# Householder step of a graph kernel: the vector v on VectorE, row head and row body as two products, tau taken into the row sum

## The chip, the cores and the metric

The kernel runs on the 8 cores of one Trainium2 chip. Each core takes 16 of the 128 batch entries; the eigenvector computation, which does not depend on the batch, is done by every core for itself. The metric is device microseconds of the slowest core, as a median of several runs. One execution was profiled, and all rows below come from its slowest core, core 3.

## The reference, cut to what matters

Two graph layers follow each other. The first needs the eigenvectors U of a normalised Laplacian of the 128x128 adjacency matrix, and the change touches only how they are found.

```python
def _L0_gnn_ref(features, A, W1, b1, W2, b2):
    deg = jnp.sum(A, axis=0) + jnp.sum(A, axis=1) - jnp.diagonal(A)
    d_inv_sqrt = jnp.where(deg > 0, jax.lax.rsqrt(deg), 0.0)
    L = jnp.diag(deg) - A
    L_norm = d_inv_sqrt[:, None] * L * d_inv_sqrt[None, :]
    _, U = jnp.linalg.eigh(L_norm)
    agg = jnp.einsum('mn,bnd->bmd', U.T, features)
    h = jax.nn.relu(agg @ W1 + b1)
    out = h @ W2 + b2
    return jnp.einsum('nm,bmd->bnd', U, out)

h = jnp.maximum(_layernorm(x, axis=-1), 0.0)
x = x + _L0_gnn_ref(h, adj, ...)
h = jnp.maximum(_layernorm(x, axis=-1), 0.0)
x = x + _L1_gnn_ref(h, adj, ...)   # two dense graph layers, then LSTMs over windows of 1 to 4 rows
```

## The kernel before, in words

The eigenvectors are found by reducing the matrix to tridiagonal form with Householder reflections (a loop of 126 steps, k = 0 to 125), counting eigenvalues with Sturm pivots on a grid, and refining. The loop runs from 10 to 291 us of the profiled span; Laplacian setup is ahead of it, bisection, refinement, the two layers and the LSTMs behind it. The loop is what the change edits.

There is no scheduler. Each engine has its own instruction list, written out by hand, and runs it in that order; between engines (and between dependent instructions of one engine) stand waits on counting semaphores. What is written first on an engine holds up what is written behind it.

Step k works on the trailing matrix A (columns w = k+1 and up, so N - w = 127 - k columns) and a column x, whose Householder vector v is to be applied:

- TensorE, function of the loop at L873: when x is ready it multiplies x, broadcast, with an identity that has x itself as its last column (`ident_x`, L877). This gives every partition the row x[w:N] and, in the last column, |x| squared, all in bank 0. Behind `a_ready` (A of the step before is final) come the column A·x into bank 2 (L884, one column) and the row x·A into bank 1 (L885), and behind `v_ready` the row v·A into bank 3 (L890). Between these stand multiplications of constants (`keep_warm`, L824) whose results nobody reads; `warm_plan` (L62) sets their columns: from step 60 on two of 512 behind the row, one of 256 behind x·A and two of 512 behind v·A. All of these products are recorded under L821.
- ScalarE, L613 to L633: `sigma` = root of |x| squared (L617), copy of the row and |x| squared to SBUF (`x_row`, L618), `neg_e2` (L621), `inv_below` (L623, a mask column over sigma), `y_scaled` (L626), `pab` (L628), the row times tau (L630), `p_betas` (L632).
- VectorE, L1312 to L1343: `beta` (sigma with alpha's sign), `inv_sigma` (L1320), `den` = alpha·beta + |x| squared, alpha + beta written back into the row (L1323), `tau` = 1/den (L1325), `q_col`, the row sum `m_col` of (x·A)·x_row (L1331, two instructions: the pass and a read of its accumulator), the next x, `k_col`, B, `tu`, the new A, and one `reciprocal` of the Sturm grid (`grid_step`, L1248). Scalar-tensor-tensor operations are recorded under the helper line L1154.
- GpSimd, L455 to L471: v (L459, written to a column of V), `ab` (L461), `tx` = v·tau (L464); then the grid row of Sturm pivots (`grid_row`: L446, L448), every fourth and fifth step a batch of diagonal entries (`diag_batch`: L429, L430, L434), and in steps 12 to 39 one of four operations that build a mask (`mask_level`: L414 to L421).

The grid rows ping-pong: GpSimd's row j needs VectorE's reciprocal of row j - 1, and the reverse. VectorE takes the reciprocal of row k - 5 at the end of step k, and GpSimd makes row k - 5 behind `tx` of step k.

From step 40 to 67 TensorE also turns one block of LSTM weights per step, steps 20 to 35 add one statistics instruction per step on VectorE, and some steps in between carry other small setup work (`setup_tensor`, `setup_act`, `setup_dve`).

## Time and profile before

| what | us |
|---|---|
| median of 3 runs | 553.22 (551.52 to 554.55) |
| the profiled execution | 552.14 |
| its span, core 3 | 550.4 |
| spans of the 8 cores | 547.2 to 550.4 |
| VectorE busy | 471.3 (86%) |
| TensorE matmul busy | 454.6 (83%) |
| ScalarE busy | 329.9 (60%) |
| GpSimd busy | 223.0 (41%) |

The profiled execution is 1.08 us under the median of the runs; its span leaves 1.74 us of it outside. In the page's view of 40 slices, TensorE, which includes the constant products, stands at 9 tenths through nearly the whole loop, and so does VectorE. The page's chain of work that ended last runs 57% on VectorE, 25% on TensorE and 10% on ScalarE. Busy shares don't say which of these sets the length of a step, so the rows of single steps are read further down: there start times matter, as instructions of one engine overlap their neighbours' ends.

### The profile page before, as it was taken

The numbers are of one execution on the slowest core, as the hardware profiler recorded it, in microseconds if no ns is written. First come the engines' busy times: TensorE is split into PE (matmuls) and PEld (weight loads), VectorE is DVE, ScalarE is ACT, GpSimd is POOL, SyncE is SP. The second block draws the span as 40 slices with busy tenths as digits, with TensorE's granted clock in tenths as the row PEclk, the third lists the DMA queues.
The fourth block names the chain that finished last, engine by engine and source line by source line (L and its number), as shares of the span: only waits on it lengthen the run. The fifth ranks groups of instructions, "written<-read, shape, count | busy, mean of one in ns | idle before, by whom it ended". The sixth has DMA issues, their size and how long they took to land.

```text
span 550.4 us, 11100 instructions; the slowest of 8 cores (547.2 to 550.4 us)
## 1 busy us (share of the span) xinstructions
PE 454.6 (83%) x2591; PEld 278.9 (51%) x2591; DVE 471.3 (86%) x2884; ACT 329.9 (60%) x1369; POOL 223.0 (41%) x835
## 2 busy tenths in 40 slices
PE   8899998899999999999994620773058999999996
PEld 4555555566666565555662520363014766445564
DVE  5899999999999999999998999997996572876665
ACT  3787776677777777777772417756001256776653
POOL 4467776776677777777875100000004000000000
PEclk9999999999999999999997775756559999999999
DMA  5400000000000000000000000000000000000002
GB/s 133 124 1 2 2 1 3 0 2 2 1 2 2 1 2 2 1 3 2 2 1 2 1 0 1 2 1 1 1 1 2 0 1 0 1 0 2 1 0 76
DMA packets 6105, 5.24 MB, mean 10 GB/s; under 512 B 244, under 2 KB 5016, under 8 KB 6040
## 3 DMA queue, kind: packets, MB, share of 16 engines
...
q14 instruction: 45, 0.37, 0.2%
...
## 4 chain that ended last, share of the span: by engine, by line
DVE 57%; PE 25%; ACT 10%; issue 4%; DMA 2%; SPq 1%; POOL 0%; DVEq 0%; ACTq 0%; POOLq 0%
PE bank L821 25%; DVE work L1154 21%; DVE step_cols L1154 12%; DVE grid_recip L1248 3%; ACT step_cols L626 3%; ACT step_cols L623 3%; DVE ident_x_odd L1154 2%; DVE work L1331 2%; DMA staged<-in_L_gnn_Whh_dram 2%; DVE work L1325 2%; DVE work L1320 2%; DVE work L1417 1%; DVE work L1419 1%; DVE work L1475 1%; ACT normal_turned L702 1%
## 5 line engine op out<-in xcount | busy, mean ns | idle before, releaser
L821 PE MATMUL bank<-ones,warm_weights 128*128 128x512 f16 (+2 forms) x734 | 212.0, 364 | 22.4 <-DVE work L1154 21.3
L821 PE MATMUL bank<-work 128*128 128x1 f32 (+46 forms) x672 | 127.4, 284 | 11.5 <-DVE work L1154 3.3
L821 PEld LDWEIGHTS bank<-work 128*128 128x128 f32 x672 | 95.7, 190 | 75.6 <-DVE work L1154 39.5
L821 PEld LDWEIGHTS bank<-ones,warm_weights 128*128 128x128 f16 x734 | 82.7, 127 | 38.5 <-issue 27.6
L1154 DVE SCALAR_TENSOR_TENSOR work<-work 128x10 f32<-128x10 f32 (+6 forms) x421 | 88.2, 247 | 11.0 <-ACT work L799 10.5
L623 ACT ACTIVATE step_cols<-below,work 128x1 f32<-128x1 f32 x126 | 37.2, 295 | 35.2 <-DVE work L1320 35.2
L626 ACT ACTIVATE step_cols<-bank,ident_tiny,step_cols 128x1 f32<-128x1 f32 x126 | 44.5, 353 | 12.3 <-ACT step_cols L623 0.8
L821 PE MATMUL bank<-H,split_weights 128*128 128x256 f16 (+2 forms) x198 | 47.6, 396 | 0.0
L790 ACT ACTIVATE work<-bank,bias_cols,sign_tmp 128x256 f32<-128x256 f32 (+2 forms) x66 | 37.0, 632 | 14.2 <-PE bank L821 14.0
L446 POOL TENSOR_SCALAR grid_next_part<-grid_recip,work 128x16 f32<-128x16 f32 x120 | 43.2, 360 | 0.1
L630 ACT ACTIVATE normal_turned<-work 128x126 f32<-128x126 f32 (+62 forms) x126 | 42.8, 340 | 0.0
L459 POOL TENSOR_SCALAR work<-ident,work 128x1 f32<-128x1 f32 x63 | 23.0, 366 | 42.9 <-DVE work L1154 42.8
L1154 DVE SCALAR_TENSOR_TENSOR work<-normal_turned,step_cols,work 128x126 f32<-128x126 f32 (+62 forms) x126 | 36.3, 288 | 4.5
L617 ACT ACTIVATE step_cols<-bank 128x1 f32<-128x1 f32 x126 | 21.6, 171 | 26.3 <-PE bank L821 25.9
L459 POOL TENSOR_SCALAR work<-ident,work,ident_x_odd 128x1 f32<-128x1 f32 x63 | 23.0, 366 | 31.7 <-DVE work L1154 30.5
L464 POOL TENSOR_SCALAR late_cols<-work 128x1 f32<-128x1 f32 x126 | 34.4, 273 | 0.4 <-issue 0.4
L461 POOL TENSOR_SCALAR late_cols<-work 128x1 f32<-128x1 f32 x126 | 34.6, 274 | 0.0
L1154 DVE SCALAR_TENSOR_TENSOR work<-bank,late_cols,work 128x126 f32<-128x126 f32 (+62 forms) x126 | 34.3, 272 | 0.0
L632 ACT ACTIVATE p_betas<-bank,work 128x1 f32<-128x1 f32 x126 | 32.8, 260 | 0.7 <-DVE ident_x_odd L1154 0.4
L628 ACT ACTIVATE step_cols<-bank,late_cols 128x1 f32<-128x1 f32 x126 | 33.1, 263 | 0.0
L821 PEld LDWEIGHTS bank<-H,split_weights 128*128 128x128 f16 x198 | 20.6, 105 | 23.0 <-issue 1.0
L821 PEld LDWEIGHTS bank<-ident_x_odd,work 128*128 128x128 f32 x126 | 18.7, 188 | 25.8 <-DVE work L1154 25.8
...
## 6 DMA issues: line engine op xcount, KB each, us to landing
...
bias_rows<-in_L_gnn_b_dram SPq DMA_DIRECT2D x2, 0.5 KB
bias_rows<-in_L_gnn_bg_dram SPq DMA_DIRECT2D x2, 0.5 KB
bias_rows<-in_L_gnn_bih_dram SPq DMA_DIRECT2D x1, 8.0 KB
```

The costliest lines, as they stand in the source:

```text
L446: then_pool(pool.tensor_scalar(grid_next_part[:, :], grid_recip[:, :], neg_e2[:, j - 1:j], d_row[:, j:j + 1], ALU.mult, ALU.add))
L459: pool.tensor_scalar(V[:, k:k + 1], ident[:, w:w + 1], beta, x_cols[k % 2], ALU.mult, ALU.add).then_inc(v_ready, 1)
L461: pool.tensor_scalar(ab, A[:, w:w + 1], beta, None, ALU.mult).then_inc(ab_ready, 1)
L464: pool.tensor_scalar(tx, V[:, k:k + 1], tau, None, ALU.mult).then_inc(tx_ready, 1)
L623: A_.activation(inv_below, below[:, w:w + 1], ACT.Copy, scale=inv_sigmas[:, k:k + 1]).then_inc(inv_below_ready, 1)
L626: A_.activation(y_scaled, bank[2][:, 0:1], ACT.Identity, bias=ident_tiny[:, w + 1:w + 2], scale=inv_below).then_inc(x_parts, 1)
L628: A_.activation(pab, bank[2][:, 0:1], ACT.Identity, bias=ab).then_inc(tu_parts, 1)
L630: A_.activation(x_row_tau[:, w + 1:N], x_row[:, w + 1:N], ACT.Copy, scale=taus[:, k:k + 1]).then_inc(update_parts, 1)
L632: A_.activation(p_betas[:, k:k + 1], bank[1][:, w:w + 1], ACT.Copy, scale=betas[:, k:k + 1]).then_inc(p_beta_ready, 1)
L790: A_.activation(unit(gate_slot[a][gi], z), unit(bank[4 * a + gi], z), GATE_FUNC[gi], bias=bias_cols[:, c:c + 1], scale=1.0 if p == 1 else ...
L821: return T.matmul(dst, lhsT, rhs, start=kw.get("start", True), stop=kw.get("stop", True))
L1154: return D.scalar_tensor_tensor(dst, in0, scalar, in1, op0, op1)
```

## The change

Four things change in the loop, and a few follow from them.

1. The row product is split. TensorE first makes a two-column product (alpha and |x| squared, the "head", bank 6, `head_psum`), then the rest of the row (bank 0, `row_psum`) without those columns. ScalarE takes sigma from the head, copies the two columns to a small tile (`heads`), and then copies the rest of the row. The setup products that used bank 6 go to bank 5, and the weight blocks use two banks in turn, not three. `warm_plan` is as it was.
2. v goes to VectorE, behind `den`; the sum alpha + beta goes to GpSimd, where v was.
3. The row sum is scaled by tau as it is made (`tau_m`), so tau no longer enters `q_col`; in its place stands `x_below` = x·inv_below. `k_col` becomes `tau_k` with `beta_tau` = beta·tau, a new instruction between the row sum and the next x; `tu` multiplies v, not tx. The row sum, the scaled row on ScalarE and `tx` now wait for all four of: x·A, alpha + beta, the copied row, tau (`sum_parts`).
4. On VectorE the reciprocal of sigma stands ahead of beta, and `grid_step` stands between `tu` and the new A and treats row k - 6. On GpSimd `diag_batch` is in three parts, ahead of `grid_row`, which still makes row k - 5.

The core of the diff:

```diff
             def grid_step(k):
-                j = k - GRID_LAG
+                j = k - 1 - GRID_LAG
...
 # GpSimd
                 gp.wait_ge(beta_ready, k + 1)
-                pool.tensor_scalar(V[:, k:k + 1], ident[:, w:w + 1], beta, x_cols[k % 2], ALU.mult, ALU.add).then_inc(v_ready, 1)
+                pool.tensor_tensor(x_rows[k % 2][:, w:w + 1], alpha, beta, ALU.add).then_inc(sum_parts, 1)
                 gp.wait_ge(a_ready, k + 1)
                 pool.tensor_scalar(ab, A[:, w:w + 1], beta, None, ALU.mult).then_inc(ab_ready, 1)
-                gp.wait_ge(tau_ready, k + 1)
                 gp.wait_ge(v_ready, k + 1)
+                gp.wait_ge(sum_parts, 4 * (k + 1))
                 pool.tensor_scalar(tx, V[:, k:k + 1], tau, None, ALU.mult).then_inc(tx_ready, 1)
+                batch, part = divmod(k - DIAG_BATCH, DIAG_BATCH)
+                if batch >= 0 and part < 3:
+                    diag_batch(part, batch * DIAG_BATCH, DIAG_BATCH, batch)
                 if k >= GRID_LAG:
                     grid_row(k - GRID_LAG)
...
 # ScalarE
-                act.wait_ge(row_psum, k + 1)
+                act.wait_ge(head_psum, k + 1)
                 if k < STEPS:
-                    A_.activation(sigma, bank[0][:, N:N + 1], ACT.Sqrt).then_inc(norm_ready, 1)
-                A_.copy(x_row[:, w:N + 1], bank[0][:, w:N + 1]).then_inc(row_copied, 1)
+                    A_.activation(sigma, bank[6][:, 1:2], ACT.Sqrt).then_inc(norm_ready, 1)
+                A_.copy(head, bank[6][:, 0:2]).then_inc(head_copied, 1)
...
+                act.wait_ge(row_psum, k + 1)
+                A_.copy(x_row[:, w + 1:N], bank[0][:, w + 1:N]).then_inc(sum_parts, 1)
...
 # TensorE
-                mm(bank[0][:, w:N + 1], x_col.to_broadcast([N, N]), ident_x[:, w:N + 1]).then_inc(row_psum, 1)
+                mm(bank[6][:, 0:2], x_col.to_broadcast([N, N]), ident_x[:, w:N + 1:N - w]).then_inc(head_psum, 1)
+                if k < STEPS:
+                    mm(bank[0][:, w + 1:N], x_col.to_broadcast([N, N]), ident_x[:, w + 1:N]).then_inc(row_psum, 1)
...
 # VectorE
-                dve.wait_ge(row_copied, k + 1)
+                dve.wait_ge(norm_ready, k + 1)
+                D.reciprocal(inv_sigma, sigma).then_inc(inv_sigma_ready, 1)
+                dve.wait_ge(head_copied, k + 1)
                 stt(beta.bitcast(I32), alpha.bitcast(I32), SIGN_BIT, sigma.bitcast(I32),
                     ALU.bitwise_and, ALU.bitwise_or).then_inc(beta_ready, 1)
-                D.reciprocal(inv_sigma, sigma).then_inc(inv_sigma_ready, 1)
                 dve.wait_ge(beta_ready, k + 1)
-                den_done = ops(stt(den, alpha, beta, norm2, ALU.mult, ALU.add))
-                D.tensor_tensor(alpha, alpha, beta, ALU.add).then_inc(sum_parts, 1)
-                after(den_done)
-                D.reciprocal(tau, den).then_inc(tau_ready, 1)
+                stt(den, alpha, beta, norm2, ALU.mult, ALU.add).then_inc(den_ready, 1)
+                stt(V[:, k:k + 1], ident[:, w:w + 1], beta, x_cols[k % 2], ALU.mult, ALU.add).then_inc(v_ready, 1)
+                dve.wait_ge(den_ready, k + 1)
+                D.reciprocal(tau, den).then_inc(sum_parts, 1)
...
-                stt(q_col, x_cols[k % 2], tau, inv_below, ALU.mult, ALU.mult).then_inc(x_parts, 1)
-                dve.wait_ge(sum_parts, 2 * (k + 1))
-                D.tensor_tensor_reduce(scratch[:, w:N], p_rowx[:, w:N], x_row[:, w:N], 1.0, 0.0,
-                                       ALU.mult, ALU.add, m_col).then_inc(x_parts, 1)
+                D.tensor_tensor(x_below, x_cols[k % 2], inv_below, ALU.mult).then_inc(x_parts, 1)
+                dve.wait_ge(sum_parts, 4 * (k + 1))
+                D.tensor_tensor_reduce(scratch[:, w:N], p_rowx[:, w:N], x_row[:, w:N], tau, 0.0,
+                                       ALU.mult, ALU.add, tau_m).then_inc(x_parts, 1)
+                D.tensor_tensor(beta_tau, beta, tau, ALU.mult).then_inc(av_parts, 1)
                 dve.wait_ge(x_parts, 3 * (k + 1))
-                stt(x_cols[(k + 1) % 2], q_col, m_col, y_scaled, ALU.mult, ALU.subtract).then_inc(x_ready, 1)
+                stt(x_cols[(k + 1) % 2], x_below, tau_m, y_scaled, ALU.mult, ALU.subtract).then_inc(x_ready, 1)
...
-                stt(tu, tx, k_col, pab, ALU.mult, ALU.subtract).then_inc(update_parts, 1)
+                stt(tu, V[:, k:k + 1], tau_k, pab, ALU.mult, ALU.subtract).then_inc(update_parts, 1)
+                grid_step(k)
                 dve.wait_ge(update_parts, 3 * (k + 1))
                 stt(A[:, w + 1:N], x_row_tau[:, w + 1:N], tu, B[:, w + 1:N], ALU.mult, ALU.subtract).then_inc(a_ready, 1)
-                grid_step(k)
```

On TensorE, one step around k = 72 before, from the row product that waits for x to the second pair of constant products:

```order
L821 MATMUL bank<-ident_x_odd 128x55 [waits x_ready]
L821 MATMUL bank<-ones,warm_weights 128x512 x2
L821 MATMUL bank<-ident_x_odd,work 128x1 [waits p_beta_ready,a_ready]
L821 MATMUL bank<-work,ident_x_odd 128x54
L821 MATMUL bank<-ones,warm_weights 128x256
L821 MATMUL bank<-work 128x54 [waits v_ready]
L821 MATMUL bank<-ones,warm_weights 128x512 x2
```

The same stretch of a step with the change:

```order
L832 MATMUL bank<-work 128x2 [waits x_ready]
L832 MATMUL bank<-work 128x54
L832 MATMUL bank<-ones,warm_weights 128x512 x2
L832 MATMUL bank<-work 128x1 [waits p_beta_ready,a_ready]
L832 MATMUL bank<-work 128x55
L832 MATMUL bank<-ones,warm_weights 128x256
L832 MATMUL bank<-work 128x55 [waits v_ready]
L832 MATMUL bank<-ones,warm_weights 128x512 x2
```

One product of two columns has come in at the front; everything else, the constant products among it, stands where it stood.

On GpSimd, one step of the later loop before, without a part of `diag_batch`. L459 is v, L461 `ab`, L464 `tx`, L446 and L448 the grid row:

```order
L459 TENSOR_SCALAR work<-ident,work 128x1 [waits beta_ready]
L461 TENSOR_SCALAR late_cols<-work 128x1 [waits a_ready]
L464 TENSOR_SCALAR late_cols<-work 128x1 [waits v_ready,tau_ready]
L446 TENSOR_SCALAR grid_next_part<-grid_recip,work 128x16 [waits grid_recip_ready,diag_ready]
L448 TENSOR_TENSOR grid_pivots<-grid_next_part,grid 128x16 [waits pool_step]
```

And with the change, in a step that has one part of the batch (L434). L467 is alpha + beta, L469 `ab`, L472 `tx`, L453 and L455 the grid row:

```order
L467 TENSOR_TENSOR work<-head_cols,work 128x1 [waits beta_ready]
L469 TENSOR_SCALAR late_cols<-work 128x1 [waits a_ready]
L472 TENSOR_SCALAR late_cols<-work 128x1 [waits sum_parts,v_ready]
L434 TENSOR_TENSOR m_parts<-tau_ms,dens 128x4 [waits p_beta_ready]
L453 TENSOR_SCALAR grid_next_part<-grid_recip,work 128x16 [waits grid_recip_ready,diag_ready]
L455 TENSOR_TENSOR grid_pivots<-grid_next_part,grid 128x16 [waits pool_step]
```

The first place holds the sum and no longer v, and `tx` waits for more; the wait of L453 reads the same, but the reciprocal that it asks for is now the one that VectorE takes in this same step, behind `tu`.

On VectorE, the middle of a step with the change, from the reciprocal of sigma (L1333) to the new A; `dens` is den, the row without a wait is v, L1346 the row sum, L1348 `beta_tau`:

```order
L1333 RECIPROCAL work<-step_cols 128x1 [waits norm_ready]
L1168 SCALAR_TENSOR_TENSOR work<-head_cols,step_cols 128x1 [waits head_copied]
L1168 SCALAR_TENSOR_TENSOR dens<-head_cols,work 128x1 [waits beta_ready]
L1168 SCALAR_TENSOR_TENSOR work<-ident,work 128x1
L1341 RECIPROCAL work<-dens 128x1 [waits den_ready]
L1344 TENSOR_TENSOR step_cols<-work,step_cols 128x1 [waits inv_below_ready]
L1346 ISA work,tau_ms<-bank,work 128x55 [waits sum_parts]
L1346 ISA tau_ms 128x1
L1348 TENSOR_TENSOR beta_tau<-work 128x1
L1168 SCALAR_TENSOR_TENSOR ident_x_odd<-step_cols,tau_ms 128x1 [waits x_parts]
```

v takes the place of the sum, `beta_tau` is one instruction more, and the reciprocal of the grid has left the place between the new A and this stretch.

## Rows read from the trace of the kernel before

**Rows 1.** Windows of L617, one per step: stretch, length, busy, count, granted clock.

```profile
9.90:38.50 28.60, 1.96 (x12) 1.00 0.37 97
38.50:117.20 78.70, 5.49 (x32) 1.00 0.01 2
117.20:179.30 62.10, 4.82 (x28) 1.00 0.01 2
179.30:289.10 109.80, 9.13 (x53) 1.00 0.01 2
```

**Rows 2.** Timeline of one step (k = 73): start us, duration us, engine, line, operation.

```profile
181.75 0.38 PE L821 MATMUL bank<-ident_x_odd,work 128*128 128x1 f32 x2
181.78 0.13 DVE L1154 SCALAR_TENSOR_TENSOR work<-work,step_cols 128x1 int32<-128x1 int32 x1
181.83 0.16 DVE L1320 RECIPROCAL work<-step_cols 128x1 f32<-128x1 f32 x1
181.95 0.22 DVE L1154 SCALAR_TENSOR_TENSOR step_cols<-work 128x1 f32<-128x1 f32 x1
181.99 0.41 PE L821 MATMUL bank<-work,ident_x_odd 128*128 128x54 f32 x2
182.02 0.29 ACT L623 ACTIVATE step_cols<-below,work 128x1 f32<-128x1 f32 x1 [0.23 <-DVE work L1320]
182.03 0.37 POOL L459 TENSOR_SCALAR work<-ident,work,ident_x_odd 128x1 f32<-128x1 f32 x1 [0.24 <-DVE work L1154]
182.09 0.15 DVE L1323 TENSOR_TENSOR work<-work 128x1 f32<-128x1 f32 x1
...
182.20 0.16 DVE L1325 RECIPROCAL work<-step_cols 128x1 f32<-128x1 f32 x1
182.24 0.27 PE L821 MATMUL bank<-ones,warm_weights 128*128 128x256 f16 x1
182.37 0.27 POOL L461 TENSOR_SCALAR late_cols<-work 128x1 f32<-128x1 f32 x1
182.41 0.35 ACT L626 ACTIVATE step_cols<-bank,ident_tiny,step_cols 128x1 f32<-128x1 f32 x1
182.45 0.43 PE L821 MATMUL bank<-work 128*128 128x54 f32 x2
182.56 0.21 DVE L1331 CUSTOM_DVE_ANT_0 work<-bank,work 128x54 f32<-128x54 f32 x1
...
182.71 0.60 PE L821 MATMUL bank<-ones,warm_weights 128*128 128x512 f16 x2
182.81 0.22 DVE L1154 SCALAR_TENSOR_TENSOR work<-step_cols,m_row 128x1 f32<-128x1 f32 x1
182.88 0.38 POOL L446 TENSOR_SCALAR grid_next_part<-grid_recip,work 128x16 f32<-128x16 f32 x1
183.07 0.26 DVE L1154 SCALAR_TENSOR_TENSOR work<-bank,late_cols,work 128x53 f32<-128x53 f32 x1
183.14 0.36 PE L821 MATMUL bank<-work 128*128 128x54 f32 x2
183.25 0.21 DVE L1154 SCALAR_TENSOR_TENSOR step_cols<-late_cols,step_cols 128x1 f32<-128x1 f32 x1
183.34 0.60 PE L821 MATMUL bank<-ones,warm_weights 128*128 128x512 f16 x2
183.35 0.22 POOL L448 TENSOR_TENSOR grid_pivots<-grid_next_part,grid 128x16 f32<-128x16 f32 x1
183.50 0.29 DVE L1154 SCALAR_TENSOR_TENSOR work<-normal_turned,step_cols,work 128x53 f32<-128x53 f32 x1
183.54 0.17 ACT L617 ACTIVATE step_cols<-bank 128x1 f32<-128x1 f32 x1 [0.22 <-PE bank L821]
...
183.71 0.24 DVE L1248 RECIPROCAL grid_recip<-grid_pivots 128x16 f32<-128x16 f32 x1
```

**Rows 3.** Groups on GpSimd: line, operation, shapes, count, busy us, mean ns, idle before.

```profile
L418 POOL TENSOR_SCALAR_AFFINE_SELECT level_masks<-level_masks 128x64 f32<-128x64 f32 x7 | 2.5, 359 | 0.0
```

98 lines of the change are left out of this document (53 added, 45 removed).

## The prediction

> **What bounds the kernel now.** I read the length of the loop's steps first, then one step in order of start times, since the busy shares alone can't tell which chain closes a step. L617 runs once per step, so its windows give mean steps: 2.38 us for steps 0 to 11, 2.46 for 12 to 43, 2.22 for 44 to 71 and 2.07 for 72 to 124 [rows 1]. That is 279 us of 550; the rest of the kernel is not edited. The granted clock is 1.00 in all four windows.
>
> The step shown takes about 2.09 us (beta to the next beta), and the reader should see in it that four chains are nearly equal [rows 2]:
>
> - VectorE itself. From beta (181.78) to the next x (182.81) 1.03 us, from x to the new A (183.50) 0.69, then the grid reciprocal (183.71), 0.16 behind which the next beta starts. It is hardly ever idle.
> - The loop over x: x at 182.81, its row product, sigma at 183.54 (0.73 later). Then beta waits for the copied row and for the grid reciprocal, which come at about the same time.
> - The loop through `y_scaled`: L1320 at 181.83, `inv_below` at 182.02, `y_scaled` at 182.41 (0.39 later), its end at 182.76, x at 182.81. This ends together with the row sum (182.56, 0.21, and the read of its accumulator).
> - TensorE. Its starts give what each product occupies: column 0.24 (181.75 to 181.99), x·A 0.25, v·A 0.26 (182.45 to 182.71), two constant products 0.43 (182.71 to 183.14), the row 0.20 (183.14 to 183.34), again 0.43, and the one of 256 columns 0.11, a quarter of those two. The sum is 1.92 of 2.09 us. The row at 183.14 starts where the constant products end, and not where x ends (183.03): TensorE is a bound or within 0.1 us of it.
>
> **The change, part by part.**
>
> *The two chains that get shorter.* Sigma comes from the head alone. A narrow product does not come much sooner than one of 54 columns, since loads and latency make up most of the 0.73; I take 0.70 here, and some 0.1 less only where rows are wide. The reciprocal of sigma starts right behind sigma (0.17 and 0.05 of semaphore time), no longer behind beta. Then from rows [rows 2]: reciprocal to `inv_below` 0.19, to `y_scaled` 0.39, to x 0.40. The loop over x is 0.70 + 0.22 + 0.19 + 0.39 + 0.40 = 1.90 us. On VectorE `x_below` no longer waits for tau, so the row sum follows tau directly (0.22 behind tau, where it was 0.36): 0.14 less. v behind den costs nothing of its own: the sum alpha + beta stood in that place, at 182.09, 0.14 behind den whose duration is 0.22, and tau waited for den in any case. `beta_tau` stands where VectorE waits for the accumulator. The grid reciprocal fills part of the 0.25 between `tu` (183.25) and A (183.50), where VectorE waited; I take 0.03 of delay for A and 0.16 less behind it. VectorE's own chain comes to about 1.85 us. If nothing else held the step, 0.2 us times 126, some 25 us, would be won.
>
> *The head on TensorE, which takes that back.* It is a ninth product, with its own weights. Nearest rows: 0.20 where the weights are loaded behind a constant product, as the row's are, and 0.25 where two such products follow each other. The row now follows the head at once, so the two take 0.43 to 0.50 where one took 0.20: 0.23 to 0.30 more. Against that, in a step that TensorE bounds, the column and v·A no longer wait for their inputs, so that their weights too are loaded ahead: 0.20 instead of 0.24 and 0.26. That gives 1.92 + 0.23 - 0.10 = 2.05 at the low end and 1.92 + 0.30 = 2.22 at the high end, with no wait at all. I take 2.08, near the low end, because the row's own 0.20 shows that a hidden load is what this engine does. That is as long as the step was. The products shrink with the row, as they did before.
>
> The Trainium skill (TensorE: Matmul & The Clock Gate, "Back-to-back issue gap") states about 81 ns per sustained matmul of 128 columns with its weight load. The rows show 0.20 us for a product in f32, recorded as two passes, so 0.10 a pass; by the page two products more would be 0.16 apiece and the gain about 0.04 us a step, 2 us over the late steps, larger. No row here shows so short a spacing.
>
> *The wait that GpSimd gets.* The grid row's wait is for a reciprocal that VectorE now takes in the same step, behind `tu`, which waits for `tx` from GpSimd. Behind the waiting L446 stand alpha + beta, `ab` and `tx` of the next step; the row sum waits for the first, B for the last. Alpha + beta has no row: below it is L448, also with two inputs and 16 columns, 0.22, above it v, 0.37. GpSimd starts an instruction that waits for nothing 0.03 ahead of the end of the one before (L459 at 182.03, 0.37 long, L461 at 182.37), and I take 0.18, near the first. The loop is then: alpha + beta 0.18, `ab` 0.24, `tx` (a form like `ab`) 0.27 and 0.05, B to `tu` 0.18, `tu` to the reciprocal 0.14 as from den to its follower, its duration 0.24 and the 0.12 that GpSimd needs behind VectorE (beta ends at 181.91, L459 starts at 182.03), L446 to L448 0.47, and L448 0.18: 2.07 us [rows 2]. With full durations in place of the overlapped ones it is 2.17, with the addition as dear as v was, 2.23. The parts of `diag_batch` lie in the 0.7 us (0.05 + 0.18 + 0.14 + 0.24 + 0.12) in which GpSimd now waits and cost nothing; if that cover were gone, 0.2 us in three steps of four. The masks don't lie there: they stand behind the grid row, so in steps 12 to 39 each adds its full time to this loop. The affine select takes 0.36 us in the mean [rows 3]; two of the four kinds are selects and two are memsets, which I put at half, so about 0.27 in the mean; rows are wider there too. The loop is then 2.07 + 0.27 + 0.1 for the wider rows = 2.44 against 2.46.
>
> *The sum*, by stage, against the profiled execution's 552.14 us:
>
> - Steps 0 to 11: wide rows make the head and the shorter chain worth most, against TensorE with only one constant product behind the row. 0.08 us less, 12 times: 1.0 less (0 to 3).
> - Steps 12 to 43: GpSimd's loop with masks, and the last four steps without them; 0.03 less, 32 times: 1.0 less (from 2 more to 4 less).
> - Steps 44 to 59: behind the row stand 512 and 128 columns, 0.16 less than later, so TensorE has room. The step goes from 2.22 to about 2.10: 16 times 0.12, 1.9 less. Steps 60 to 71 have full constant products and one turned block each: no gain. Together 1.9 less (0 to 4).
> - Steps 72 to 124: TensorE 2.08 and GpSimd 2.07 in the step shown against its 2.09, all shrinking alike. 0.5 less; the range is 3 less to 5 more.
> - Behind the loop: one batch part and one grid reciprocal come later, 0.4 more.
>
> In sum 4.0 less, 548.1 in the profiled execution's terms. The median of the runs stands 1.08 above that execution, so 549.2 us.
>
> **The rivals.**
>
> - *Forecast, chance 0.40:* TensorE and GpSimd's loop catch the step about where it was; 547 to 550 us, little of the 25 us is left.
> - *TensorE packs the head for nothing, 0.15:* if a product takes 0.16 to 0.18 when its input is there, TensorE's sum falls to about 1.95 and the loop over x sets the step: 0.1 us over some 100 steps, and 543 us or a little less. For it: only the row shows the hidden case, and it is one product between two constant ones. Against: two products in a row take 0.25 in the rows. By the Trainium skill's 81 ns (same page and section) this would be the result.
> - *No difference, 0.26:* the early stages win 2 and the late ones lose it; 551 to 555 us. That includes the case that the change does not do what it says: sigma comes no sooner because the head's latency is that of the row, and GpSimd's chain delays the row sum by what tau no longer does.
> - *Slower, 0.19, one mechanism:* GpSimd's new loop closes the step. It decides as soon as alpha + beta takes more than about 0.2 us, since the loop is at 2.07 against a step of 2.09. At 2.17 it costs 0.1 us over 53 late and some 30 early steps, less the 3 us won elsewhere: about 558 us. For it: every one of its parts is in series. Against: the starts on GpSimd overlap by 0.03 us a piece. The Trainium skill (GPSIMD Engine Reference, "Engine selection") gives elementwise work with two inputs to VectorE and calls GpSimd about twice as slow; here v on GpSimd took 0.37 against 0.22 for such an operation on VectorE, and a two-input addition of one column is in no row.
>
> **How the numbers follow.** The likeliest case gives 549.2. The range of 542 to 557.5 takes in the packed head, all of no difference, and most of the slower case. About 0.5% (2.8 us) is what a measurement of this kernel can tell from no change. Faster by more than that: most of the forecast and the packed head, 0.50. Within: 0.32. Slower: 0.18.
>
> **What the profile after would show.** Right: sigma to x 1.2 us (the 0.22, 0.19, 0.39 and 0.40 above), where it was 1.36 (2.09 less 0.73); the column product starting where constant products end in late steps, no longer where A ends; L446's counterpart starting only behind the grid reciprocal; steps 44 to 59 near 2.1 us, steps 72 and up near 2.07; the masks' steps near 2.4. Wrong: late steps under 2.0 us (the head is cheaper than its rows say), or over 2.12 with the row sum released by GpSimd (the slower case) or by TensorE. A lower granted clock in the loop would upset all of it; the rows give no reason, as TensorE does more and not less.

## The result: slower, and the profile after

The changed kernel takes 568.75 us in the median of four runs (563.88 to 573.17), the kernel before beside it 553.88. The ratio is 1.0203, with a 95% interval of 1.0123 to 1.0283. In some executions (here 571.28 and 573.17) the cores of a die run for a while at a lower granted clock; such executions are left out of the ratios, and below I compare kernels by the length of their loop, as a median over the eight cores, which a few such cores hardly move. The profiled execution took 563.88 us; its spans are 555.0 to 558.2 us on seven cores and 562.2 on core 7, the slowest. The median of the eight is 556.7, before 548.8: 7.9 us more.

The windows of L626 (sigma, once per step) on core 4 of the changed kernel, with the columns of [rows 1]:

```profile
9.80:38.00 28.20, 1.97 (x12) 1.00 0.33 87
38.00:120.80 82.80, 5.49 (x32) 1.00 0.01 2
120.80:183.00 62.20, 4.89 (x28) 1.00 0.01 2
183.00:296.10 113.10, 9.07 (x53) 1.00 0.01 2
```

From the starts of sigma on every core, the medians are:

| steps | before | after | difference | predicted |
|---|---|---|---|---|
| 0 to 11 | 28.6 | 28.6 | +0.1 | -1.0 |
| 12 to 43 | 78.6 | 82.8 | +4.1 | -1.0 |
| 44 to 71 | 62.0 | 62.1 | +0.1 | -1.9 |
| 72 to 124 | 109.6 | 113.1 | +3.4 | -0.5 |
| loop | 278.9 | 286.7 | +7.9 | -4.4 |

So the loop is all of it. The page after, its busy times and the chain of work that ended last (by engine), and three groups (busy and mean ns, then idle before with the releaser):

```profile
PE 470.3 (84%) x2843; PEld 310.4 (55%) x2843; DVE 469.4 (84%) x3010; ACT 348.2 (62%) x1495; POOL 204.0 (36%) x867
...
PE 41%; DVE 35%; POOL 11%; issue 5%; ACT 4%; DMA 2%; SPq 1%; POOLq 0%; DVEq 0%
...
L453 POOL TENSOR_SCALAR grid_next_part<-grid_recip,work 128x16 f32<-128x16 f32 x120 | 43.5, 363 | 86.2 <-DVE grid_recip L1262 86.2
L1346 DVE CUSTOM_DVE_ANT_0 work<-bank,work 128x127 f32<-128x127 f32 (+62 forms) x126 | 35.8, 284 | 23.3 <-POOL work L467 17.7
L639 ACT ACTIVATE step_cols<-bank,late_cols 128x1 f32<-128x1 f32 x126 | 32.9, 261 | 31.6 <-POOL late_cols L469 30.3
```

GpSimd, the least busy engine (204 us), now stands in the chain with 11%. Its grid row waits 86 us for VectorE's reciprocal, and VectorE's row sum waits 18 us for GpSimd's sum alpha + beta: they wait for each other in turn. VectorE is 2 us less busy than before in a longer loop. The waits between 12 and 301 us (total, times, longest) say how often:

```profile
POOL grid_next_part L453 <- DVE grid_recip L1262: 85.7, 119, 1.0
...
DVE work L1346 <- POOL work L467: 17.7, 75, 0.9
```

One late step of the changed kernel from the timeline of core 7 (start, duration; idle before in brackets), to be laid beside [rows 2]:

```profile
226.35 0.53 PE L832 MATMUL bank<-work 128*128 128x1 f32 x4
...
226.60 0.22 POOL L455 TENSOR_TENSOR grid_pivots<-grid_next_part,grid 128x16 f32<-128x16 f32 x1
226.67 0.17 DVE L1344 TENSOR_TENSOR step_cols<-work,step_cols 128x1 f32<-128x1 f32 x1
...
226.78 0.19 POOL L467 TENSOR_TENSOR work<-head_cols,work 128x1 f32<-128x1 f32 x1
...
227.01 0.26 DVE L1346 CUSTOM_DVE_ANT_0 work<-bank,work 128x37 f32<-128x37 f32 x1 [0.17 <-POOL work L467]
...
227.20 0.28 POOL L472 TENSOR_SCALAR late_cols<-work 128x1 f32<-128x1 f32 x1
...
227.31 0.22 DVE L1168 SCALAR_TENSOR_TENSOR ident_x_odd<-step_cols,tau_ms 128x1 f32<-128x1 f32 x1
...
227.57 0.25 DVE L1168 SCALAR_TENSOR_TENSOR work<-bank,late_cols,work 128x36 f32<-128x36 f32 x1
...
227.58 0.63 PE L832 MATMUL bank<-ident_x_odd 128*128 128x2 f32 x4
...
227.74 0.21 DVE L1168 SCALAR_TENSOR_TENSOR step_cols<-work,step_cols 128x1 f32<-128x1 f32 x1
227.86 0.25 DVE L1262 RECIPROCAL grid_recip<-grid_pivots 128x16 f32<-128x16 f32 x1
...
228.05 0.60 PE L832 MATMUL bank<-ones,warm_weights 128*128 128x512 f16 x2
...
228.29 0.37 POOL L453 TENSOR_SCALAR grid_next_part<-grid_recip,work 128x16 f32<-128x16 f32 x1 [0.65 <-DVE grid_recip L1262]
...
228.49 0.28 PE L832 MATMUL bank<-ident_x_odd,work 128*128 128x1 f32 x2
...
228.63 0.39 PE L832 MATMUL bank<-work,ident_x_odd 128*128 128x36 f32 x2
...
228.74 0.22 POOL L455 TENSOR_TENSOR grid_pivots<-grid_next_part,grid 128x16 f32<-128x16 f32 x1
```

The loop closes through both engines: grid row (226.60), alpha + beta 0.18 later, the row sum 0.23, x 0.30, `tu` 0.43, the grid reciprocal 0.12, GpSimd's start behind it 0.43 (0.25 of duration and 0.18 of waking up), its second instruction 0.45. That is 2.14 us, the step. Without GpSimd the row sum could have started about 0.1 earlier: `x_below` starts at 226.67, but the column and x·A, recorded as one row from 226.35, end at 226.88.

### The profile page after: what moved, and what is told of

Its sections match the earlier page's. It is cut to its first block, busy times and chain, and to the rows that moved or that the text cites. A ratio compares the mean times of both kernels' runs of the same rounds, so it can differ in the third digit from the quotient of the medians.

```text
span 562.2 us, 11762 instructions; the slowest of 8 cores (555.0 to 562.2 us)
## 1 busy us (share of the span) xinstructions
PE 470.3 (84%) x2843; PEld 310.4 (55%) x2843; DVE 469.4 (84%) x3010; ACT 348.2 (62%) x1495; POOL 204.0 (36%) x867
## 4 chain that ended last, share of the span: by engine, by line
PE 41%; DVE 35%; POOL 11%; issue 5%; ACT 4%; DMA 2%; SPq 1%; POOLq 0%; DVEq 0%
PE bank L832 40%; DVE work L1168 11%; POOL grid_next_part L453 4%; DVE work L1346 4%; DVE step_cols L1168 4%; POOL grid_pivots L455 3%; DVE grid_recip L1262 2%; POOL work L467 2%; DMA staged<-in_L_gnn_Whh_dram 2%; DVE work L1434 1%; DVE work L1436 1%; DVE beta_tau L1348 1%; DVE work L1492 1%; DVE ident_x_odd L1168 1%; ACT normal_turned L713 1%
## 5 line engine op out<-in xcount | busy, mean ns | idle before, releaser
L832 PEld LDWEIGHTS bank<-work 128*128 128x128 f32 x798 | 112.6, 192 | 53.5 <-DVE work L1168 42.1
L832 PE MATMUL bank<-work 128*128 128x2 f32 (+40 forms) x798 | 131.4, 269 | 8.2 <-DVE work L1168 4.4
L453 POOL TENSOR_SCALAR grid_next_part<-grid_recip,work 128x16 f32<-128x16 f32 x120 | 43.5, 363 | 86.2 <-DVE grid_recip L1262 86.2
L1346 DVE CUSTOM_DVE_ANT_0 work<-bank,work 128x127 f32<-128x127 f32 (+62 forms) x126 | 35.8, 284 | 23.3 <-POOL work L467 17.7
L832 PEld LDWEIGHTS bank<-ident_x_odd 128*128 128x128 f32 x252 | 33.4, 190 | 26.1 <-DVE ident_x_odd L1168 25.8
L832 PE MATMUL bank<-ident_x_odd 128*128 128x2 f32 x252 | 41.5, 275 | 1.6 <-DVE ident_x_odd L1168 1.4
L472 POOL TENSOR_SCALAR late_cols<-work 128x1 f32<-128x1 f32 x126 | 35.8, 284 | 2.3 <-PE bank L832 2.1
L469 POOL TENSOR_SCALAR late_cols<-work 128x1 f32<-128x1 f32 x126 | 35.7, 283 | 0.0
L1168 DVE SCALAR_TENSOR_TENSOR dens<-head_cols,work 128x1 f32<-128x1 f32 x126 | 28.6, 227 | 4.4
L626 ACT ACTIVATE step_cols<-bank 128x1 f32<-128x1 f32 x126 | 21.6, 172 | 17.0 <-PE bank L832 7.5
```

The lines of the kernel that those rows point to most:

```text
L453: then_pool(pool.tensor_scalar(grid_next_part[:, :], grid_recip[:, :], neg_e2[:, j - 1:j], d_row[:, j:j + 1], ALU.mult, ALU.add))
L469: pool.tensor_scalar(ab, A[:, w:w + 1], beta, None, ALU.mult).then_inc(ab_ready, 1)
L472: pool.tensor_scalar(tx, V[:, k:k + 1], tau, None, ALU.mult).then_inc(tx_ready, 1)
L832: return T.matmul(dst, lhsT, rhs, start=kw.get("start", True), stop=kw.get("stop", True))
L1168: return D.scalar_tensor_tensor(dst, in0, scalar, in1, op0, op1)
L1346: D.tensor_tensor_reduce(scratch[:, w:N], p_rowx[:, w:N], x_row[:, w:N], tau, 0.0, ALU.mult, ALU.add, tau_m).then_inc(x_parts, 1)
```

## The experiments

In this table, of each kernel the loop (125 steps), its part from 12 to 43, the mean step from 72 to 99, and the ratio of times to the kernel before with its interval, all in us but the ratio. "Parts" are those of the change; "R" is the reciprocal of sigma ahead of beta, which belongs to part 4.

| run | what it is | loop | 12-43 | step 72-99 | ratio |
|---|---|---|---|---|---|
| before | | 278.9 | 78.6 | 2.09 | 1 |
| after_again | parts 1 to 4 | 286.6 | 82.7 | 2.17 | 1.020 [1.008, 1.033] |
| e1_grid | after, reciprocal of the grid as before | 284.1 | 76.5 | 2.21 | - |
| e2_mask | after, masks ahead of the grid row | 278.0 | 75.6 | 2.15 | - |
| e3_scale | before, row sum scaled by a column | 284.1 | 79.1 | 2.15 | 1.009 [1.004, 1.013] |
| e4_warm | after, 512 constant columns less | - | 82.8 | - | 1.073 [1.067, 1.078] |
| e5_order | parts 1, 2, 3 and R | 274.5 | 75.9 | 2.08 | 0.994 [0.988, 1.000] |
| e6_joined | after without the split product | 285.7 | 82.7 | 2.15 | 1.010 [1.006, 1.015] |
| e7_head | part 1 | 275.0 | 78.0 | 2.05 | 0.988 [0.982, 0.994] |
| e8_unscaled | parts 1, 2 and R | 281.5 | 77.9 | 2.16 | 1.006 [1.003, 1.009] |
| e9_recip | part 1 and R | 279.0 | 79.6 | 2.10 | 1.006 [1.003, 1.008] |
| e10_part4 | grid of part 4 alone | - | - | 2.35 | 1.093 [1.091, 1.095] |
| e11_filled | parts 1, 2, 3 | 272.8 | 75.0 | 2.08 | 0.989 [0.982, 0.996] |
| e12_v_gpsimd | parts 1, 3 | 275.6 | 77.6 | 2.08 | 1.000 [0.993, 1.006] |
| e13_filled_warm | e11, 256 constant columns less | 271.5 | 75.0 | 2.04 | 0.984 [0.964, 1.003] |
| e14_head_warm | e7, 256 constant columns less | 275.3 | 78.0 | 2.05 | 0.990 [0.982, 0.998] |

A dash stands where too few executions allow a ratio, or where a fallen clock upsets the stage. The intervals of about 1% are wide beside the differences in the loop, which from step 12 on agrees between the cores whose clock held within some 0.3 us in each stage. The runs were made on several chips; e11 and e13, which are the same kernel up to step 59, come from two of them and differ by less than 0.1 us from 12 to 43. I rest on the loop.

**Where the time of the change goes.** e1_grid undoes the place of VectorE's reciprocal alone:

```diff
-                j = k - 1 - GRID_LAG
+                j = k - GRID_LAG
...
-                grid_step(k)
                 dve.wait_ge(update_parts, 3 * (k + 1))
                 stt(A[:, w + 1:N], x_row_tau[:, w + 1:N], tu, B[:, w + 1:N], ALU.mult, ALU.subtract).then_inc(a_ready, 1)
+                grid_step(k)
```

> The changed kernel with the grid reciprocal of VectorE put back behind the new A, where it treats row k - 5 as before; all else as changed. Theory G (GpSimd's loop, closed through the reciprocal behind tu, sets the step): the step of the late loop falls from 2.13 to about 2.0, the masks' steps by 0.2 to 0.3, in all 15 us faster than the changed kernel, some 7 faster than the kernel before; the row sum no longer waits for L467. Theory P (TensorE's chain head, row, constant products, column, x.A sets it, and GpSimd only ends at the same time): late steps stay at 2.08 to 2.13, only the steps with masks gain, 5 to 7 us in all, so about equal to the kernel before.

Steps with masks get 0.2 us shorter, late steps 0.04 longer, and the loop 2.6 us shorter in all: neither case of the expectation. By k modulo 4 the late steps take 2.07, 2.13, 2.37 and 2.26 (steps 72 to 99). In the last two of the four, VectorE's grid reciprocal waits 0.13 to 0.14 us for GpSimd's row, which now stands behind parts of `diag_batch`. So the run doesn't isolate the ping-pong: the two moves of part 4 fit only each other. e5_order and e10_part4 below take both.

e2_mask puts the masks where GpSimd waits anyway:

```diff
-                if k >= GRID_LAG:
-                    grid_row(k - GRID_LAG)
                 if 0 <= k - MASKS_AT < 4 * LEVELS:
                     mask_level(*divmod(k - MASKS_AT, 4))
+                if k >= GRID_LAG:
+                    grid_row(k - GRID_LAG)
```

> The changed kernel with the mask operations of GpSimd moved ahead of the grid row, into the time in which it waits for the reciprocal. Theory G: the steps 12 to 39 fall by the mask's time, 0.15 to 0.66 us (about 0.27 in the mean, so 5 to 8 us in all), the late steps stay at 2.13. Theory P: the masks' steps fall less than 0.1 each, under 3 us in all.

Steps 12 to 43 get 7.2 us shorter and are then 3.0 shorter than before the change. Most of the other 1.5 us of the 8.7 stands in five single steps, 47, 63, 79, 95 and 111. There the changed kernel takes 0.2 to 0.3 us more than e2, as GpSimd starts its grid row 0.47 us behind the end of the reciprocal where 0.18 is usual, and is in e2. Step 79 on core 4 of the changed kernel:

```profile
198.01 0.25 DVE L1262 RECIPROCAL grid_recip<-grid_pivots 128x16 f32<-128x16 f32 x1
...
198.72 0.35 POOL L453 TENSOR_SCALAR grid_next_part<-grid_recip,work 128x16 f32<-128x16 f32 x1 [0.96 <-DVE grid_recip L1262]
```

The two kernels have the same instructions in these steps, so the cause of the late start stays open. It puts 0.02 us into the mean of steps 72 to 99: 2.17 in the changed kernel, 2.15 in e2, and 2.15 in the neighbours of those steps in both. A step with a mask in the changed kernel (core 7):

```profile
53.34 0.22 POOL L455 TENSOR_TENSOR grid_pivots<-grid_next_part,grid 128x16 f32<-128x16 f32 x1
...
53.52 0.66 POOL L425 TENSOR_SCALAR_AFFINE_SELECT level_masks<-level_masks 128x64 f32<-128x64 f32 x1
...
54.26 0.19 POOL L467 TENSOR_TENSOR work<-head_cols,work 128x1 f32<-128x1 f32 x1
54.42 0.28 POOL L469 TENSOR_SCALAR late_cols<-work 128x1 f32<-128x1 f32 x1
54.48 0.33 DVE L1346 CUSTOM_DVE_ANT_0 work<-bank,work 128x111 f32<-128x111 f32 x1 [0.91 <-POOL work L467]
```

The mask (0.66 here, 0.24 to 0.66 in the seven on this line, 0.36 in their mean) stands between the grid row and the sum for which VectorE waits 0.91 us.

e5_order undoes all of part 4 but the reciprocal of sigma:

```diff
 # GpSimd
+                if k >= GRID_LAG:
+                    grid_row(k - GRID_LAG)
                 batch, part = divmod(k - DIAG_BATCH, DIAG_BATCH)
-                if batch >= 0 and part < 3:
-                    diag_batch(part, batch * DIAG_BATCH, DIAG_BATCH, batch)
-                if k >= GRID_LAG:
-                    grid_row(k - GRID_LAG)
+                if batch >= 0 and part < 2:
+                    for p in ((0, 1), (2,))[part]:
+                        diag_batch(p, batch * DIAG_BATCH, DIAG_BATCH, batch)
```

(and VectorE's part as in e1_grid)

> The changed kernel with part 4 of the change undone: the grid reciprocal stands behind the new A again and treats row k-5, and diag_batch stands behind the grid row. The masks are then at the end of GpSimd's step as in the kernel before. Parts 1 to 3 stay. Theory (the loop GpSimd to VectorE and back, closed within one step, is what holds late steps; with the reciprocal behind A, GpSimd need not wait within the step): late steps 2.00 to 2.05 us, steps 12 to 39 near 2.4 us, the loop 272 to 275 us, 4 to 6 us faster than the kernel before (548 to 550 us). Rival (the head on TensorE or the scaled row sum holds late steps by itself): late steps stay at 2.10 to 2.15, and the time is that of the kernel before or 1 to 3 us above it.

The loop is 12.1 us shorter than after and 4.4 shorter than before, as expected, but late steps took 2.08 and not 2.00 to 2.05. e10_part4 is the counterpart, the grid of part 4 on the kernel before (GpSimd's order and VectorE's as in the change, nothing else).

```diff
                 stt(tu, tx, k_col, pab, ALU.mult, ALU.subtract).then_inc(update_parts, 1)
+                grid_step(k)
                 dve.wait_ge(update_parts, 3 * (k + 1))
                 stt(A[:, w + 1:N], x_row_tau[:, w + 1:N], tu, B[:, w + 1:N], ALU.mult, ALU.subtract).then_inc(a_ready, 1)
-                grid_step(k)
```

> The kernel before with part 4 alone as far as it concerns the grid: VectorE's grid reciprocal between tu and the new A, for row k-6, and the diagonal entries in three parts ahead of the grid row. No head, v on GpSimd, unscaled row sum. Theory (GpSimd and VectorE then wait for each other in turn within one step): the loop is L446 to L448 0.45, L448 to v 0.18, v 0.34, ab 0.27, tx 0.30, B to tu 0.18, tu to the reciprocal 0.12, the reciprocal 0.25, GpSimd's start behind it 0.18: 2.27 us where the step was 2.05, in steps with masks 0.27 more; the loop 300 to 310 us, the time 572 to 585 us. Rival (part 4 costs only together with the row sum's wait for GpSimd): late steps within 0.05 of 2.05, the time 551 to 560 us, more only in the steps with masks.

Late steps take 2.35 us, for an expected 2.27, where they took 2.09; in steps 12 to 39 they take 2.82 against 2.47. The wait is the expected one (total, times, longest, between 180 and 250 us on core 7):

```profile
POOL grid_next_part L447 <- DVE grid_recip L1250: 22.8, 30, 1.0
```

From a step between 98 and 109, by core, they take 3.06 to 3.12 and single ones more: the granted clock has fallen. Two windows of core 7, the granted clock behind the busy times; TensorE was busy 53.5 of 60 us ahead of the fall:

```profile
180.00:240.00 60.00, 53.45 (x335) 34.30 (x333) 51.44 (x359) 41.92 (x208) 38.60 (x146) 1.00 0.01 2
240.00:300.00 60.00, 56.88 (x281) 40.97 (x280) 43.57 (x307) 34.19 (x172) 33.27 (x125) 0.68 0.00 1
```

So the ping-pong of part 4 costs 0.26 us a late step on the kernel before, where the dearer v is on GpSimd, and 0.08 to 0.09 on top of parts 1 to 3 (2.17 against 2.08).

**The reference run and the head.** after_again is the changed kernel once more.

> The changed kernel once more, as the reference for its neighbours. It should repeat: about 8 us longer than the kernel before (ratio 1.015 to 1.02), the loop of 125 steps 286.7 us on the median core where the kernel before has 278.9, late steps 2.13 us.

It repeats: the loop is within 0.1 us, late steps the same.

e7_head takes part 1 alone:

```diff
-                mm(bank[0][:, w:N + 1], x_col.to_broadcast([N, N]), ident_x[:, w:N + 1]).then_inc(row_psum, 1)
+                mm(bank[6][:, 0:2], x_col.to_broadcast([N, N]), ident_x[:, w:N + 1:N - w]).then_inc(head_psum, 1)
+                if k < STEPS:
+                    mm(bank[0][:, w + 1:N], x_col.to_broadcast([N, N]), ident_x[:, w + 1:N]).then_inc(row_psum, 1)
```

> The kernel before with the split of the row product alone (head in bank 6, setup products moved, sigma from the head, the copies of the two columns and of the row apart). By the prediction's price of 0.23 to 0.30 us for the head on a TensorE that is full at 1.92 of 2.09 us, late steps get 0.1 us longer (2.14), about 5 to 8 us on the time. If the head is nearly free there (constant products shift, weights are loaded ahead): within 1 us of the kernel before, or up to 3 us faster through the earlier sigma.

It is 3.9 us shorter in the loop and 1.2% faster, where I had expected 5 to 8 us more: on balance the head gains. Sigma starts 0.69 us behind x in its late steps, where it was 0.73, and the step is shorter by as much. In the kernel before, beta starts 0.06 or 0.07 behind the end of the copy that it waits for, in e7 0.14 behind it. This suggests that the loop over x closed the late steps before, 0.04 us above VectorE's own row of work. e6_joined takes the split out of the changed kernel.

```diff
-                mm(bank[6][:, 0:2], x_col.to_broadcast([N, N]), ident_x[:, w:N + 1:N - w]).then_inc(head_psum, 1)
-                if k < STEPS:
-                    mm(bank[0][:, w + 1:N], x_col.to_broadcast([N, N]), ident_x[:, w + 1:N]).then_inc(row_psum, 1)
+                mm(bank[0][:, w:N + 1], x_col.to_broadcast([N, N]), ident_x[:, w:N + 1]).then_inc(row_psum, 1)
```

> The changed kernel with the head and the row as one product again (bank 0, as before the change); ScalarE still takes sigma and copies the two columns and then the row. If the extra product costs the 0.23 us on TensorE of the prediction and this holds late steps: late steps 0.05 to 0.1 us shorter (2.03 to 2.08), 5 us or more off the time. If GpSimd's loop holds them: late steps stay at 2.13, within 1 us of the changed kernel. If sigma from two columns comes sooner and that matters: early steps (0 to 11, wide rows) get 0.05 us longer, 1 us on the time.

Without the split the late steps are 0.02 us shorter and the loop 1.0: where GpSimd and VectorE close the step, an earlier sigma brings nothing.

e4_warm takes one constant product of 512 columns out of the changed kernel from step 60 on.

```diff
-    return (512, 512), (256,), (512, 512)
+    return (512,), (256,), (512, 512)
```

> The changed kernel with one constant product of 512 columns, not two, behind the row from step 60 on (0.21 us of TensorE a step less). Theory P: the column product starts 0.2 earlier, the late steps fall from 2.13 to about 2.0, some 8 us less over 66 steps. Theory G: the late steps stay within 0.03 of 2.13, since the row sum waits for alpha + beta on GpSimd. In both the granted clock could fall; it is 1.00 in these steps so far.

On the four cores whose granted clock held through them, steps 72 to 99 took 2.17 us, as in the changed kernel: no gain, so TensorE's packing is not what holds it. Then, on four of the eight cores before step 100, the clock fell and steps took 3.1 to 3.2.

**The scale of the row sum, and VectorE's own row of work.** e3_scale on the kernel before:

```diff
-                D.tensor_tensor_reduce(scratch[:, w:N], p_rowx[:, w:N], x_row[:, w:N], 1.0, 0.0,
+                D.tensor_tensor_reduce(scratch[:, w:N], p_rowx[:, w:N], x_row[:, w:N], ones[:, 0:1], 0.0,
```

> The kernel before with one edit: the row sum's scale is a column of ones in SBUF and not the constant 1.0, so the result is the same. In the changed kernel the pass over 37 columns takes 0.26 us where it took 0.19 of 38 before, and its accumulator comes 0.06 later. Theory R (the scale from a column is what makes it slower, and the row sum is on the path): the kernel before gets 0.05 to 0.06 us a step slower, 6 to 8 us in all, 560 us. Its rival (the longer time comes from the neighbours of the changed kernel, or VectorE has room): no more than 1 us.

A column in the place of the constant costs 0.06 us a step and 5.2 us in the loop. e8_unscaled then undoes part 3 in e5_order (scale 1.0, tau in `q_col` again, `tu` multiplies `tx`).

```diff
-                D.tensor_tensor(x_below, x_cols[k % 2], inv_below, ALU.mult).then_inc(x_parts, 1)
-                dve.wait_ge(sum_parts, 4 * (k + 1))
+                dve.wait_ge(tau_ready, k + 1)
+                stt(x_below, x_cols[k % 2], tau, inv_below, ALU.mult, ALU.mult).then_inc(x_parts, 1)
+                dve.wait_ge(sum_parts, 3 * (k + 1))
...
-                stt(tu, V[:, k:k + 1], tau_k, pab, ALU.mult, ALU.subtract).then_inc(update_parts, 1)
+                stt(tu, tx, tau_k, pab, ALU.mult, ALU.subtract).then_inc(update_parts, 1)
```

> Parts 1 and 2 without 3 and 4: the kernel before with the head as a product of its own, v on VectorE behind den, alpha + beta on GpSimd, and the reciprocal of sigma first; the row sum is unscaled (scale 1.0), tau is back in the column's product. It differs from the run with part 4 undone (late steps 2.05, loop 274.5 us) only in part 3. By the price of the scaled row sum found on the kernel before (0.06 us a step, 5 us): late steps near 2.00, loop 270 to 272 us, 2 to 4 us less than that run, 7 to 9 us faster than the kernel before. Rival (in this order of work the scaled row sum pays for itself, since tau leaves the path that leads to the next x): loop 275 us or more, late steps 2.05 or more.

My theory lost and the rival on record won: without the scale the loop is 7.0 us longer, not 3 shorter. e9_recip moves VectorE's reciprocal of sigma in e7_head, and on ScalarE also `neg_e2` behind `inv_below`, as the change has it:

```diff
-                A_.activation(neg_e2[:, k:k + 1], bank[6][:, 1:2], ACT.Copy, scale=-1.0, bias=-TINY)
                 act.wait_ge(inv_sigma_ready, k + 1)
                 A_.activation(inv_below, below[:, w:w + 1], ACT.Copy, scale=inv_sigmas[:, k:k + 1]).then_inc(inv_below_ready, 1)
+                A_.activation(neg_e2[:, k:k + 1], bank[6][:, 1:2], ACT.Copy, scale=-1.0, bias=-TINY)
...
+                dve.wait_ge(norm_ready, k + 1)
+                D.reciprocal(inv_sigma, sigma).then_inc(inv_sigma_ready, 1)
                 dve.wait_ge(row_copied, k + 1)
...
-                D.reciprocal(inv_sigma, sigma).then_inc(inv_sigma_ready, 1)
```

> The kernel before with the head as a product of its own (late steps 2.00, loop 275.0 us) and, on top, the reciprocal of sigma ahead of beta, as in part 4. If the path over inv_below and y_scaled closes steps there: 0.03 to 0.05 us less per step, loop 270 to 272 us. If VectorE's own row of work or the way over v on GpSimd closes them: no less, or up to 0.1 us more a step, since beta, and with it v and den, start 0.05 to 0.16 us later: loop 275 to 282 us.

Together they cost 4.0 us: the second case of its expectation. No run separates the two moves here. In late steps the column e9 below puts the cost between the reciprocal, beta and den on VectorE, and x starts no later behind the row sum than in e7, so ScalarE's move isn't seen there. To see both runs, I took the distances from start to start on VectorE from the timelines, as means over the eight cores and the steps from 72 to 98 that have the same instructions (us):

```
distance on VectorE           before  e7    e9    e8    e5    e11   e12   e13   after
grid reciprocal to the next    0.16  0.16  0.16  0.16  0.16  0.16  0.16  0.16  0.18*
beta, reciprocal, to den       0.18  0.15  0.20  0.20  0.20  0.15  0.15  0.15  0.26
den to tau                     0.25  0.25  0.25  0.32  0.32  0.32  0.25  0.32  0.27
tau to the row sum             0.36  0.36  0.36  0.33  0.21  0.25  0.32  0.19  0.43
row sum to x                   0.25  0.25  0.24  0.24  0.30  0.31  0.31  0.33  0.31
x to tu                        0.43  0.43  0.44  0.43  0.43  0.43  0.43  0.44  0.43
tu to A                        0.25  0.25  0.24  0.28  0.25  0.25  0.25  0.25  0.29
A to the grid reciprocal       0.19  0.19  0.19  0.18  0.20  0.19  0.19  0.19  -
sum                            2.08  2.04  2.08  2.14  2.06  2.06  2.06  2.02  2.15
* after: A to the reciprocal of sigma; its grid reciprocal lies between tu and A
```

The sums are the steps by construction, whichever engine closes them: a wait lies inside a distance. (Steps that carry another instruction are left out here; they make the means of the first table 0.01 to 0.02 longer.) From beta to den, VectorE takes 0.15 with the reciprocal of sigma in between. With it ahead of beta it takes 0.20: 0.02 for the reciprocal, and 0.17 in which den waits for beta with nothing in between. v behind den costs 0.01 to 0.02 more than the sum did, by the column after (0.27 for 0.25); the 0.32 of e5, e8, e11 and e13 has another cause on top (last section). The scaled row sum costs 0.06 and saves 0.12 between tau and the pass, because `x_below` no longer waits for tau. e8 has the costs of parts 2 and R without that saving, and 0.04 at `tu` on top (last section).

e11_filled is e5_order with the reciprocal of sigma behind beta again, so parts 1 to 3 alone, and e12_v_gpsimd takes part 2 out of that as well (v on GpSimd, the sum on VectorE).

```diff
-                dve.wait_ge(norm_ready, k + 1)
-                D.reciprocal(inv_sigma, sigma).then_inc(inv_sigma_ready, 1)
                 dve.wait_ge(head_copied, k + 1)
...
+                D.reciprocal(inv_sigma, sigma).then_inc(inv_sigma_ready, 1)
                 dve.wait_ge(beta_ready, k + 1)
```

> The changed kernel with all of part 4 undone, the order of the reciprocal of sigma too: it stands behind beta again, between beta and den. Theory (VectorE's own row of work is what closes late steps, and an instruction between two that depend on each other costs almost nothing): with the reciprocal first, the rows give 0.02 + 0.18 us from it over beta to den; with it in between, 0.02 + 0.12 as before the change. Late steps 2.01 to 2.02 us where the same kernel with the reciprocal first has 2.07, the loop 268 to 270 us where that has 274.5, about 10 us faster than the kernel before (543 to 545 us, ratio 0.980 to 0.985). Rival (the path over inv_below and y_scaled, which starts 0.05 us later then, or the constant products on TensorE close them): late steps 2.05 or more, the loop 273 us or more, within 1 us of 550 us.

```diff
-                pool.tensor_tensor(x_rows[k % 2][:, w:w + 1], alpha, beta, ALU.add).then_inc(sum_parts, 1)
+                pool.tensor_scalar(V[:, k:k + 1], ident[:, w:w + 1], beta, x_cols[k % 2], ALU.mult, ALU.add).then_inc(v_ready, 1)
...
-                stt(V[:, k:k + 1], ident[:, w:w + 1], beta, x_cols[k % 2], ALU.mult, ALU.add).then_inc(v_ready, 1)
+                D.tensor_tensor(x_row[:, w:w + 1], alpha, beta, ALU.add).then_inc(sum_parts, 1)
```

> The kernel of the row above with part 2 undone too: v on GpSimd, alpha + beta on VectorE behind den. That is parts 1 and 3 alone. Theory (VectorE's own row of work): from den over the sum to tau the rows give 0.25 us, from den over v to tau 0.32, so late steps come 0.06 us shorter still, 1.95 to 1.97, the loop 262 to 266 us, 537 to 541 us. Rival (v on GpSimd, 0.37 us long, brings tx and the product v A late, or TensorE is full at 2.0 us): late steps 2.00 or more, the loop 268 us or more.

e11 against e5 is the reciprocal's place alone. It gained 1.7 us of the 5 or so expected, 0.2 of it in late steps; e12 lost 2.9 us where 7 or more less were expected, 2.6 of them in steps 12 to 43, where GpSimd has the masks and v is 0.18 longer than the sum. Late steps are the same in both: what VectorE saved between beta and tau came back as a wait between tau and the row sum (0.25 and 0.32, for 0.21 in e5). A third thing closes those steps. Core 3 of e11_filled:

```profile
200.02 0.17 ACT L626 ACTIVATE step_cols<-bank 128x1 f32<-128x1 f32 x1 [0.18 <-PE bank L832]
200.07 0.61 PE L832 MATMUL bank<-ones,warm_weights 128*128 128x512 f16 x2
...
200.51 0.54 PE L832 MATMUL bank<-work 128*128 128x1 f32 x4
...
201.09 0.26 DVE L1345 CUSTOM_DVE_ANT_0 work<-bank,work 128x43 f32<-128x43 f32 x1
```

The column product starts 0.44 behind the constants (which occupy 0.43), so it waits for them; the row sum starts 1.07 behind sigma. e13 cuts one of those two to 256 columns, and e14 does the same in e7_head as a control:

```diff
-    return (512, 512), (256,), (512, 512)
+    return (512, 256), (256,), (512, 512)
```

> The kernel with parts 1 to 3 (reciprocal of sigma between beta and den, grid as before the change), and of the two constant products behind the row one of 512 columns cut to 256 from step 60 on. In its twin with 512 the column product starts exactly where the constant products end (0.40 us behind their start), and the row sum waits 0.05 us for x A. Theory (the loop x, head, row, constants, column, x A, row sum, x on TensorE is the floor of 2.06 us there): late steps 0.05 us shorter, 2.00 to 2.02 in steps 72 to 99, then VectorE's own row of work closes them; 3 to 4 us off the loop of 272.75 us. Rival (the column waits for A, not for the constants): late steps stay at 2.06. If the granted clock falls, as it did with 512 columns less, steps in which it is down are left out of the reading.

> The kernel before with the head as a product of its own, and the same cut of 256 columns from step 60 on. There the row sum does not wait for x A and VectorE's distances fill the step (2.02 us in steps 72 to 99): by the same theory no gain, within 0.01 us a step. By the rival that TensorE's constants close the late steps of every version: 0.04 us shorter.

The same place in e13_filled_warm:

```profile
198.90 0.17 ACT L626 ACTIVATE step_cols<-bank 128x1 f32<-128x1 f32 x1 [0.18 <-PE bank L832]
198.95 0.50 PE L832 MATMUL bank<-ones,warm_weights 128*128 128x512 f16 x2
...
199.29 0.56 PE L832 MATMUL bank<-work 128*128 128x1 f32 x4
...
199.88 0.26 DVE L1345 CUSTOM_DVE_ANT_0 work<-bank,work 128x43 f32<-128x43 f32 x1
```

0.98 instead of 1.07, late steps 2.04 instead of 2.08, and no change at all in the control (2.05 and 2.05). TensorE's constants are the floor of e11 and e12, and not of e7. The clock held at 1.00 through e13's loop. e13 has the shortest loop of all, 7.3 us under before; its ratio is too wide to rank it against e7 and e11 by time.

## Why the prediction was wrong, point by point

It gave 549.2 us, with a range that ended at 557.5; the kernel came out at 568.75, and each of its executions lay above the range. By its own steps:

- *What bounds the kernel now.* It named four chains as nearly equal, which was sound: by e7 the loop over x stood some 0.04 us above VectorE's own row of work, and e14 shows that TensorE's constants don't hold e7. But it then let TensorE and GpSimd set the new step, and put VectorE's own chain at about 1.85 (its terms give 1.82). That was the least supported figure. In e13_filled_warm, where least else holds VectorE, it takes 2.02, so the 25 us that the head was said to take back were never there.
- *The two chains that get shorter.* The reciprocal of sigma ahead of beta was counted as a gain on the loop over x. It costs 0.05 us between beta and den, 1.7 us in the loop by itself (e5 against e11) and up to 4.0 together with ScalarE's move (e9 against e7). "v behind den costs nothing of its own" missed 0.01 to 0.02 us a step. The step tau to row sum, 0.14 less, was right in kind (0.12), but the scaled pass costs 0.06 (e3, and e5 against e8), which had no term.
- *The head on TensorE, +0.23 to 0.30.* The price was right and it was not the step's. In the late step above head and row take 0.47 from start to start (227.58 to 228.05), where the row took 0.20 [rows 2] and 0.43 to 0.50 was forecast; the column's 0.14 (228.49 to 228.63) for 0.24 gives 0.10 back, as forecast. Yet e7 is 0.04 us a late step shorter, and e4 gained nothing by 0.2 less on TensorE. By the Trainium skill's 81 ns (TensorE: Matmul & The Clock Gate, "Back-to-back issue gap") I had estimated 0.16 for the two passes of a product; the column agrees with it, and the pair of head and row, at 0.47, does not. So the rival in which TensorE packs the head for nothing did not come either.
- *The wait that GpSimd gets.* This step failed, and with it the base of the masks' steps below. That the two engines wait for each other in turn was right. The path was not: it was added up over `ab`, `tx` and B, but `tx` ends at 227.48 and B starts at 227.57, right behind its neighbour on VectorE. The loop runs over alpha + beta, the row sum and x, which take 0.79 from alpha + beta to B where the forecast had 0.74. GpSimd's start behind the reciprocal's start took 0.43 for 0.36. In all it is 2.14 for 2.07, against a step of 2.09, and only the forecast's 2.07 let the loop pass as harmless. The point of decision was off too: alpha + beta takes 0.16 from start to start, under the 0.2 that I had asked for, and the loop closed the step all the same. That steps 72 to 99 take 2.17, the number that the rival priced, is luck: their neighbours take 2.15, and the late starts of steps 79 and 95 make up the rest. The batch parts are hidden, as said: outside those steps k modulo 4 makes no difference (2.14 to 2.15).
- *The masks.* They add their time, as said: against e2 the steps take 0.18 to 0.32 more by kind, 0.25 in the mean, for a predicted 0.27. What failed is the base, "0.1 for the wider rows": without masks these steps take 2.37 and not 2.17. The sum was then 2.62 for a predicted 2.44, 4.1 us more over the stage instead of 1.0 less. The 0.1 was not worked out from the row sum, B and A at 100 columns; it only brought the sum to the measured 2.46.
- *Steps 44 to 59, 1.9 less.* 0.1 less. e7 alone has 1.0 less there, and e11 1.1; part 4 takes it back.
- *The rivals.* "Slower", at 0.19, was the case that came: GpSimd's new loop closes the step. It priced 5.3 us in the late steps and 3 in early ones, and 3.4 and 4.1 were measured. Its 558 us fell short because the 3 us won elsewhere did not come (those stages took 0.2 more) and the slowest core was in no term.
- *The slowest core.* Some 4 us of the 11.7 between the two profiled executions are in no term. Core 7 needed 32.3 us for its first 12 steps where the median core needed 28.6 (last section).
